# A whole two-layer transformer on one core: a half norm moved into the stream, three pairs of PSUM banks for latent attention's first chunks, and softmax totals turned before they are inverted

## The edit

1. The quantised layer of batch 0 after the second attention joins the list of norms that run spread over the stream; `norm_phase` is left with groups 2 and 3, batch 1. Behind its products it issues 30 matmuls whose result nobody reads.
2. The 26 VectorE pieces of a norm in the stream follow each other every 2, 1.5 and 2 steps instead of every step.
3. The row of softmax totals, which stands 32 times over in each block of 32 partitions, was inverted in four reciprocals of 128 columns. Now VectorE transposes it in 32x32 blocks, inverts one number of each 32, and transposes a broadcast of that back.
4. Latent attention's first 12 chunks use three pairs of banks in turn, its first small uses alternate between two banks, and the keys and values of batch 1 are made later.
5. `EARLY` of the other attentions is 10 instead of 8.

```diff
-def norm_phase(nc, m, a, dram):
+def norm_phase(nc, m, a, dram, first):
...
+                for n in range(WARM):
+                    nc.tensor.matmul(m.ps[:, 0, 0:P], m.ident[:], m.ident[:], start=True, stop=True)
+            for g in groups:
                 pe.wait_ge(normed[g % 2], normed_by(int(linear), g))
                 turn(g)
...
-        NORM_USES = {("turn", 0): 36, ("turn", 1): 38, ("line", 0): 40, ("line", 1): 42, ("turn", 2): 51, ("turn", 3): 53}
...
+        HALVES = (4, 3, 4)
+        def quantise_at(n, piece):
+            return 9 + piece * HALVES[n] // 2
...
-            if n + 1 < len(layers) and pair == PAIRS - 1:
+            if (n + 1 < len(layers) or b + 1 < B) and pair == PAIRS - 1:
                 norms.append((begins[i] + when(i)["out", 1], b, i))
...
-                v.reciprocal(a.inverse[:, cols], a.total[:, cols]).then_inc(inverted, 1)
+            def turn_total(i, s):
...
+                v.transpose(a.turned[:], a.total[:]).then_inc(total_turned, 1)
+            def invert(i, s):
...
+                v.reciprocal(a.inverses[:], a.turned[:].rearrange("p (b q) -> p b q", q=QB)[:, :, 0])\
+                    .then_inc(inverted, 1)
+            def spread_inverse(i, s):
...
+                v.transpose(a.inverse[:].rearrange("p (b q) -> p b q", q=QB),
+                            a.inverses[:].unsqueeze(2).to_broadcast([P, BANK // QB, QB])).then_inc(spread, 1)
...
+        chunk_banks = m.ps[:, 4:6, :], m.ps[:, 0:2, :], m.ps[:, 2:4, :]
...
+        EARLY = PER_STEP * LEAD
...
+            return chunk_banks[c % 3 if c < EARLY else 0]
...
-                 (("k", 0, 0, -14), ("k", 0, 1, -13), ("k", 1, 0, -9), ("v", 0, 0, -8), ("k", 1, 1, -7),
-                  ("v", 1, 0, -6))]
+                 (("k", 0, 0, -11), ("k", 0, 1, -6), ("v", 0, 0, -4), ("k", 1, 0, -2), ("k", 1, 1, 2), ("v", 1, 0, 8))]
...
+            return mix if n < EARLY_USES and n % 2 else small
...
             def chunk(c):
                 i, (s, pair, parts) = c // NC, chunks[c % NC]
-                if c >= 1:
+                if c >= EARLY:
                     pe.wait_ge(maxed, c)
+                elif c >= 3:
+                    pe.wait_ge(maxed, c - 2)
...
-        norm_phase(nc, m, a, dram)
+        norm_phase(nc, m, a, dram, first=GROUPS // B)
```

More of the change, by code:

```diff
@@ L313, in normed_by @@
         def normed_by(n, g):
-            return GROUPS // 2 * n + g // 2 + 1
+            return (GROUPS - first) // 2 * n + (g - first) // 2 + 1
+        groups, some_tiles, used = range(first, GROUPS), range(first * TPG, TILES), slice(first * TPG, TILES)
         @block.tensor
@@ L335, in _ @@
             if linear:
-                for pair in range(0, GROUPS, 2):
+                for pair in groups[::2]:
                     for g in (pair, pair + 1):
-                        pe.wait_ge(quantised, g + 1)
+                        pe.wait_ge(quantised, g - first + 1)
                         turn(g)
                     for g in (pair, pair + 1):
-                        pe.wait_ge(copied, g + 1)
+                        pe.wait_ge(copied, g - first + 1)
                         nc.tensor.matmul(m.ps[:, g, :], m.ones_row[:], m.ffn_bias[:], start=True, stop=False)
@@ L356, in measure @@
             def measure(add, n):
-                for g in range(GROUPS):
+                for g in groups:
                     tiles = slice(g * TPG, (g + 1) * TPG)
                     if add:
-                        dve.wait_ge(product, g + 1)
+                        dve.wait_ge(product, g - first + 1)
                         link(nc.vector.tensor_tensor(m.x[:, tiles, :], m.x[:, tiles, :],
@@ L365, in measure @@
                 link(last)
-                for t in range(TILES):
+                for t in some_tiles:
                     last = nc.vector.bn_aggr(mv[:, t, :], stats[:, t, :])
                 link(last)
-                nc.vector.tensor_scalar(var[:], mv[:, :, 1], EPS, None, ALU.add).then_inc(var_ready, 1)
+                nc.vector.tensor_scalar(var[:, used], mv[:, used, 1], EPS, None, ALU.add).then_inc(var_ready, 1)
                 dve.wait_ge(std_ready, n + 1)
-                link(nc.vector.reciprocal(rstd[:], var[:]))
-                nc.vector.scalar_tensor_tensor(shift[:], mv[:, :, 0], -1.0, rstd[:], ALU.mult, ALU.mult)\
+                link(nc.vector.reciprocal(rstd[:, used], var[:, used]))
+                nc.vector.scalar_tensor_tensor(shift[:, used], mv[:, used, 0], -1.0, rstd[:, used], ALU.mult, ALU.mult)\
                     .then_inc(shift_ready, 1)
@@ L382, in _ @@
             if linear:
-                for g in range(0, GROUPS, 2):
+                for g in groups[::2]:
                     normalise(g + 1)
@@ L390, in _ @@
                 measure(True, 1)
-            for g in range(1, GROUPS, 2):
+            for g in groups[1::2]:
                 normalise(g)
@@ L397, in _ @@
                 act.wait_ge(var_ready, n + 1)
-                nc.scalar.activation(var[:], var[:], ACT.Sqrt).then_inc(std_ready, 1)
+                nc.scalar.activation(var[:, used], var[:, used], ACT.Sqrt).then_inc(std_ready, 1)
                 act.wait_ge(shift_ready, n + 1)
-                for g in range(0, GROUPS, 2):
+                for g in groups[::2]:
                     if n:
-                        act.wait_ge(turned, g + 1)
+                        act.wait_ge(turned, g - first + 1)
                     for t in range(g * TPG, (g + 1) * TPG):
@@ L411, in _ @@
                             .then_inc(latent_copied, 1)
-                for g in range(GROUPS):
-                    act.wait_ge(turned, n * GROUPS + g + 1)
+                for g in groups:
+                    act.wait_ge(turned, n * len(groups) + g - first + 1)
                     nc.scalar.activation(m.xn_t[:, g * BANK:(g + 1) * BANK], m.ps[:, 4 + g, :], ACT.Copy)\
@@ L821, in _ @@
                     at = i * NS + when["total", s] + 1
-                    for quarter in range(QUARTERS):
-                        inverts_at[at + quarter] = (i, s, quarter)
-                    norms_at[at + QUARTERS] = (i, s)
+                    turns_at[at] = (i, s)
+                    inverts_at[at + 1] = (i, s)
+                    norms_at[at + 4] = (i, s)
             for g in range(BEGIN, LAST + 1):
@@ L910, in stream_phase @@
         chunk_banks = m.ps[:, 4:6, :], m.ps[:, 0:2, :], m.ps[:, 2:4, :]
-        EARLY = 8
+        EARLY = 10
         def chunk_ps(c):
@@ L987, in when, with norm_uses, norm_dve, norm_act @@
             return at
-        NORM_USES = {("turn", 0): 36, ("turn", 1): 38, ("line", 0): 40, ("line", 1): 42, ("turn", 2): 51, ("turn", 3): 53}
-        NORM_DVE = {("stats", 0): 2, ("stats", 1): 3, ("gather", 0): 5, ("invert", 0): 6, ("stats", 2): 42,
-                    ("stats", 3): 44, ("gather", 1): 45, ("invert", 1): 47} | {("quantise", n): 9 + n for n in range(26)}
-        NORM_ACT = {("root", 0): 5, ("even", 0): 7, ("even", 1): 8, ("root", 1): 46, ("even", 2): 48, ("even", 3): 49}
+        HALVES = (4, 3, 4)
+        def quantise_at(n, piece):
+            return 9 + piece * HALVES[n] // 2
+        def norm_uses(n):
+            at = quantise_at(n, 25)
+            return {("turn", 0): at + 2, ("turn", 1): at + 4, ("line", 0): at + 6, ("line", 1): at + 8,
+                    ("turn", 2): at + 17, ("turn", 3): at + 19}
+        def norm_dve(n):
+            at = quantise_at(n, 25)
+            return {("stats", 0): 2, ("stats", 1): 3, ("gather", 0): 5, ("invert", 0): 6, ("stats", 2): at + 8,
+                    ("stats", 3): at + 10, ("gather", 1): at + 11, ("invert", 1): at + 13} | \
+                {("quantise", piece): quantise_at(n, piece) for piece in range(26)}
+        def norm_act(n):
+            at = quantise_at(n, 25)
+            return {("root", 0): 5, ("even", 0): 7, ("even", 1): 8, ("root", 1): at + 12, ("even", 2): at + 14,
+                    ("even", 3): at + 15}
         uses = [(begins[i] + at, kind, i, part) for i in range(1, ITEMS) for (kind, part), at in when(i).items()]
@@ L1000, in stream_phase @@
         for i, (n, b, pair, _) in enumerate(items):
-            if n + 1 < len(layers) and pair == PAIRS - 1:
+            if (n + 1 < len(layers) or b + 1 < B) and pair == PAIRS - 1:
                 norms.append((begins[i] + when(i)["out", 1], b, i))
         uses += [(start + at, kind, n, part) for n, (start, _, _) in enumerate(norms)
-                 for (kind, part), at in NORM_USES.items()]
+                 for (kind, part), at in norm_uses(n).items()]
         uses.sort()
@@ L1010, in stream_phase @@
         for n, (start, _, _) in enumerate(norms):
-            for (kind, part), at in NORM_DVE.items():
+            for (kind, part), at in norm_dve(n).items():
                 dve_at.setdefault(start + at, []).append((kind, n, part))
-            for (kind, part), at in NORM_ACT.items():
+            for (kind, part), at in norm_act(n).items():
```

(45 more changed lines are left out.)

42 lines of the change are left out of this document (26 added, 16 removed).

## What the kernel has to compute

```python
x = x + _L0_attn_a_ref(_layernorm(x), ...)   # no mask, one key and value head for all 16 query heads
x = x + _L0_ffn_ref(_layernorm(x), ...)      # FP6 quantised blocks of 32, then x @ weight.T + bias
x = x + _L0_attn_b_ref(_layernorm(x), ...)   # causal, keys and values of each head
x = x + _L0_ffn_ref(_layernorm(x), ...)      # the same quantised linear layer again
x = x + _L1_attn_a_ref(_layernorm(x), ...)   # causal, keys and values from a latent of 32
x = x + _L1_ffn_ref(_layernorm(x), ...)      # 8 experts, top 2, and a shared one
x = x + _L1_attn_b_ref(_layernorm(x), ...)   # causal, with biases
x = x + _L1_ffn_ref(_layernorm(x), ...)
```

## Where the time went without the edit

| what | value |
|---|---|
| time, median of 3 | 2599.82 us |
| the profiled execution's own time | 2605.97 us |
| its span | 2604.2 us |
| TensorE (PE) busy | 2471.6 us, 95% |
| VectorE (DVE) busy | 1683.0 us, 65% |
| ScalarE (ACT) busy | 1209.6 us, 46% |
| GpSimd (POOL) busy | 1241.0 us, 48% |
| norm phase: first and last instruction begin | 1380.74 and 1433.74 us |
| latent phase: first matmul, first chunk | 1435.15 and 1450.77 us |
| clock granted to TensorE, 1380 to 1470 us | about half (0.50 to 0.59) |

### Profiler output for the unedited kernel

How to read it: one execution, slowest core, us unless ns; L and a number is a source line. 1 busy time by engine, 2 the same in 40 slices (tenths; PEclk the granted TensorE clock), 3 DMA queues, 4 the chain that set the end, 5 groups by cost and what they waited for, 6 DMA issues and landing times. The chain is left out here.

```text
span 2604.2 us, 48515 instructions
## 1 busy us (share of the span) xinstructions
PE 2471.6 (95%) x20021; PEld 1295.5 (50%) x20021; DVE 1683.0 (65%) x2161; ACT 1209.6 (46%) x1813; POOL 1241.0 (48%) x812
## 2 busy tenths in 40 slices
PE   7999999989999999999995799999989999999989
PEld 4444444334444444555553466666554555555545
DVE  5777767967756765666667366666455666666654
ACT  4544445445455445444542244444435554454531
POOL 4877767857775544555551000100005455555530
PEclk9999999999999999999995599999899999999989
DMA  2000000000000000000001100000000000000000
GB/s 83 1 1 1 1 1 1 1 1 1 1 1 1 1 1 1 1 1 1 1 1 22 33 3 3 3 3 3 1 1 1 1 1 1 1 1 1 1 1 17
DMA packets 18654, 13.01 MB, mean 5 GB/s; under 512 B 3074, under 2 KB 17795, under 8 KB 18308
## 3 DMA queue, kind: packets, MB, share of 16 engines
q1 hardware_dynamic: 18436, 9.92, 1.5%
HBM read 8.87 MB, written 1.05 MB: 4 GB/s over the span
## 5 line engine op out<-in xcount | busy, mean ns | idle before, releaser
L1471 POOL TENSOR_TENSOR sums<-sums,p 128x1024 f32<-128x1024 f32 (+3 forms) x384 | 816.7, 2127 | 371.1 <-PE ps L1123 330.1
L1311 DVE TENSOR_REDUCE half_max<-ps 128x2 f32<-128x1024 f32 (+3 forms) x384 | 441.4, 1151 | 312.4 <-PE ps L1102 299.7
L1212 ACT ACTIVATE p<-ps 128x1024 f32<-128x1024 f32 (+3 forms) x384 | 347.5, 917 | 220.2 <-PE ps L1079 161.3
L1076 PE MATMUL ps<-q,k 64*128 64x512 f32 (+3 forms) x1792 | 427.3, 555 | 0.0
L857 POOL TENSOR_TENSOR sums<-sums,p 128x1024 f32<-128x1024 f32 (+3 forms) x160 | 277.1, 1732 | 188.0 <-PE ps L621 171.7
L1123 PE MATMUL ps<-p,v 128*64 128x512 f32 (+3 forms) x1536 | 340.5, 558 | 0.0
L1079 PE MATMUL ps<-max_row,pick 64*128 64x512 f32 (+3 forms) x896 | 326.5, 725 | 0.0
L1332 DVE RECIPROCAL inverse<-total 128x128 f32<-128x128 f32 x256 | 240.6, 942 | 15.8 <-ACT total L1251 12.0
L1102 PE MATMUL ps<-k_near,q_near 64*128 64x512 f32 (+2 forms) x896 | 196.8, 436 | 29.5 <-DVE half_max L1311 27.8
L1693 ACT ACTIVATE p<-ps 128x2048 f32<-128x2048 f32 (+1 forms) x80 | 136.6, 1708 | 164.5 <-PE ps L1596 92.4
L773 DVE TENSOR_REDUCE half_max<-ps 128x2 f32<-128x1024 f32 (+3 forms) x128 | 128.9, 1009 | 109.3 <-PE ps L600 97.3
(11 more groups left out here) (284 smaller groups left out, 3977.7 us busy)
## 6 DMA issues: line engine op xcount, KB each, us to landing
q_w<-in_wq SPq DMA_DIRECT2D x3, 512.0 KB, 5.4
o_w<-in_wo SPq DMA_DIRECT2D x3, 512.0 KB, 7.1
x<-in_x SPq DMA_DIRECT2D x4, 256.0 KB, 4.7
k_w<-in_wk SPq DMA_DIRECT2D x2, 512.0 KB, 6.7
v_w<-in_wv SPq DMA_DIRECT2D x2, 512.0 KB, 7.9
out<-x SPq DMA_DIRECT2D x4, 256.0 KB, 2.3
p<-in_wq_t SPq DMA_DIRECT2D x1, 512.0 KB, 5.2
p<-in_w_out SPq DMA_DIRECT2D x1, 512.0 KB, 7.2
```

The lines of the kernel that those rows point to most:

```text
L1076: nc.tensor.matmul(out[:, head, 0:width], a.k[rows, owner(i) % 3, k * P:(k + 1) * P], a.q[rows, i % 3, s * BANK + lo:(s + 1) * BANK], star ...
L1212: act.activation(probabilities(g)[:, :, lo:BANK], score[g % 2][:, :, 0:BANK - lo], ACT.Exp)\
L1311: last = v.tensor_reduce(out, chunk_ps(c)[:, :, 0:hi - lo], AX.X, ALU.max, negate=True)
L1471: pool.tensor_tensor(sums, sums, probabilities(g)[:, :, lo:BANK], ALU.add).then_inc(summed, 1)
```

## Measured

New time over old: 0.9839, so faster.

The changed kernel takes 2558.25 us (median of 4 runs, 2550.36 to 2564.93) against 2600.9 us before (4 runs): ratio 0.9839, 95% interval 0.9802 to 0.9877, or 42.65 us less by the medians. The profiled execution is 46.3 us shorter in span (2557.9 against 2604.2 us).

| stage | before, us | after, us | change |
|---|---|---|---|
| opening and stream | 1380.8 | 1373.0 | -7.8 |
| norm phase | 54.3 | 39.2 | -15.1 |
| latent phase, first matmul to first scores | 44.2 | 22.0 | -22.2 |
| first scores to the experts' first matmul | 361.9 | 366.8 | +4.9 |
| experts, up to the last attention | 91.7 | 88.7 | -3.0 |

A forecast was written before the change was run, and what follows sets the result against it. TensorE was taken to bound the stream. The terms 18 + 6 - 11 + 10 + 16 + 6 = 45 us gave 2555 us, lowered to 2550 us for other idle time that may shrink; range 2525 to 2578 us.

The forecast's parts named there:

- Another 5 us: Whole kernel: some idle time elsewhere in the stream may shrink too, so 2550 us was said instead of 2555.
- Spacing of the norm pieces: Stream, 500 to 600 and 850 to 1000 us: wider spacing and cheaper inversions give back about 18 of 24 us.
- The cheaper inversions: Softmax totals: 1.6 us against four times 0.94, near 200 us of VectorE's time, only about 6 us of the end.
- The third norm in the stream: Norm added to the stream: costs TensorE some 8 us of turns and products and perhaps 3 us of waits.
- The norm phase: One quantisation round, 14 us, and about 3 us of sums and turns go; fillers cost some 7; net gain 10.
- the price of the fillers: Norm phase: 30 fillers take 8.24 us at full clock, about twice that at half clock, and cost some 7 us.
- The latent start: Latent phase, first matmul to first scores: 24 us instead of 44; 4 of the 20 come back as later keys and values.
- An earlier return to the full clock: Listed after the latent start: the full clock returning earlier gives about 6 us more.
- The way to the other side: No VectorE time or slow transposes: late maxima hold TensorE 50 us, fillers fail, 2620 us; slower by over 0.5% 0.03.

## Looking back

### Why the prediction was right, and where its sum was not

**The outcome.** Forecast were 2550 us, 2525 to 2578, and faster; measured were 2558.25 us and 42.65 us less, against 45 in the sum of the terms. Another 5 us had been taken off because idle time elsewhere in the stream might shrink; it did not, as TensorE's idle time fell by 2.2 us from 45 to 500 us and grew by 2.7 us from 600 to 850 us. Two causes carry the measured gain, and runs show them: with the latent phase alone put back the kernel took 2573.48 us (15.2 us more), and with the norm pieces (VectorE's 26 pieces of each quantised layer) alone back at every step it took 2575.72 us (17.5 us more). Together that is 33 of the 43 us. Three other parts (the half norm moved, the fillers, the cheaper inversions), put back alone, moved the time by less than 5 us each, which the runs cannot settle. `EARLY` 10 was not put back alone; the last attention with its experts took 670.0 us with it and the old reciprocals, against 671.3 us before.

**Spacing of the norm pieces: 18 us forecast, together with cheaper inversions.** Right in size. The order of VectorE's work is fixed, so a row maximum behind a piece comes late, and TensorE cannot make the next chunk. TensorE waited 21.8 us for maxima before, 13.0 us after, and 23.5 us with the pieces back at every step. With spacing and cheaper inversions but the third norm left out of the stream, the stream ended 21.8 us earlier than before: 13.0 us of it are idle time of TensorE, and 8.8 us are busy time of the same number of matmuls, with a granted clock of 0.99 and not 0.93 from 850 to 1000 us. The forecast gave the spacing and the cheaper inversions one sum; most of the idle time goes to the spacing, as the kernel before with only wider spacing lost 9.7 us of it. That kernel took 2587.34 us, 13.4 us less, but only 8.3 us of its gain lie in the stream; 6.6 us lie in the latent phase, whose program was unchanged and whose clock differed. The 17.5 us above hold the third norm's pieces too. How much of the clock's share the spacing causes is not shown: three executions of one stream program with equal idle time ended up to 4.9 us apart.

**The cheaper inversions: 6 us forecast.** About right: with the four reciprocals alone put back it took 2562.64 us, 4.4 us more, which the spread of the runs does not settle. Transposes and small reciprocal take 1.66 us, where 1.6 us was estimated, against 3.77 us. VectorE lost 172 us of busy time for that small gain, since it was not the engine that sets the end. The Trainium skill (VectorE: DVE Perf Modes, "The three transpose paths") says that VectorE transposes blocks of 32x32 only; that limit fits this use, as each total stands 32 times over in a block and one column of each turned block holds all that is needed. For 128x128 in bf16 it states 311 ns; here 128x512 in float32 took 701 to 711 ns.

**The third norm in the stream (batch 0's second quantised layer): 11 us of cost forecast, 14.0 us measured.** With both batches back in the norm phase the stream ended at 1359.0 us and not at 1373.0. The idle part was mis-sized, 7.6 us where 3 were forecast: beside late maxima TensorE also waited for the one bank that the norm's turns share with the other small products. The work itself came to about 6.3 us of busy time, where 8 were forecast.

**The norm phase: 10 us of net gain forecast, 15.1 us measured.** The 14 us for a round of quantisation and 3 us for sums and turns stand: without the fillers the phase took 37.1 us, 17.2 us less than before. The step that failed is the price of the fillers. The opening's 8.24 us was read as their price at full clock, and doubled because the norm phase runs at half. But the opening's fillers too began at the slower pace: there as here, the first 14 instructions followed each other every 0.21 us and the others every 0.11 us. In the norm phase they took 8.24 us once more, the granted clock rising from 0.50 to 1.00 (from 1.2 to 2.4 GHz) 2.8 us after their start. An estimate from the two paces is 6.7 us for all 60 instructions at full clock and 12.8 us at half. Without the fillers the norm phase was 2.1 us shorter, where 7 us had been forecast as their cost. The Trainium skill (TensorE: Matmul & The Clock Gate, "Part 1: The HAM clock gate") says that the slow clock is the default and that activity releases it. The trace agrees, as the clock rose under the fillers.

So the half norm as a whole, 15.5 us off the norm phase for 14.0 us onto the stream, is worth 1.5 us by the profile and 4.4 us by the times. The forecast had it at 6 us (17 us saved, 11 us paid), so its gain is hardly there.

**The latent start: 20 us, of which 4 come back as later keys and values, forecast; 22.2 us shorter, of which 4.9 come back, measured.** Right, also in its mechanism, but both measured numbers hold some of the clock. With the latent phase put back the start took 40.1 us, so banks and order are worth 18.1 us of it. With one pair of banks TensorE waited 9.8 us for maxima in that stretch even though it began at full clock, with three pairs 1.4 us. Waits of 3.3 us for copies out of the one small bank went as well, and TensorE had 6.5 us less to do, mostly as the keys and values of the second batch no longer come first. The other 4 us are not shown to come from this change or from the fillers: the kernel before with only the spacing changed also took 40.2 us there instead of 44.2 us, at a full clock in its first 9 us. The stretch behind the first scores took 357.2 us with the latent phase put back and 360.7 or 360.8 us in three kernels with the new one, so the later keys and values cost about 3.5 us. The 366.8 us of the changed kernel hold a spell at half clock besides, from 1476 to 1490 us.

**An earlier return to the full clock: 6 us forecast, none measured.** This step failed. The clock did return, at 1404.4 us, but after a stretch in which TensorE was busy 5.14 of 8 us it fell again and stayed at half from about 1418 to 1438 us. Without the fillers the latent start took 25.6 us instead of 22.0, the norm phase 37.1 instead of 39.2, and the kernel 2557.77 us, the same time within what the runs can show.

**The way to the other side** (no VectorE time for the third norm in causal steps, transposes over 1.9 us each, fillers that do not bring the clock back, 2620 us) did not come about: transposes took 0.70 and 0.71 us, and VectorE was busy 59% of the stretch with the third norm. The total came out near 45 us because errors cancelled: the clock's 6 us missing and 3 us more for the third norm, against 5 us more in the norm phase and some more in the latent start. That part is luck.

### What to carry to other kernels

Background work on an engine with a fixed order is paid by its density beside the deadline and not by the engine's busy share: running the same pieces every 1.5 to 2 steps instead of every step gave 13 to 18 us, while taking 10% of all VectorE work away gave about 4, which the runs do not settle. Work moved from a bare phase into a pipeline whose bottleneck it also uses is only moved; count the bottleneck's own share of it, and the waits for shared buffers, before counting it as hidden. Where a pipeline starts with nothing to do, idle banks of later stages let its first steps overlap, and what the first steps don't need belongs behind them. Before a row is used as the price of an instruction at full clock, look at its pace from window to window.

### What the runs showed of the hardware that was not expected

- Thirty filler matmuls of 128x128 took 8.24 us both in the opening and in the norm phase, as both began at the slower pace: 14 of the 60 instructions started in the first 2.8 us, 0.21 us apart, and the others followed 0.11 us apart once the clock had risen.
- The full clock they won was lost again within 17 us of the start of the fillers, with TensorE busy 5.14 of 8 us in between, and came back only after some 20 us in which it was busy 18.65 of 20 us (12.00 of 12, then 6.65 of 8). The runs do not show which gap let it fall.
- The granted clock is not the same from one execution to the next of the same code: one stream program with equal idle time ended at 1373.0, 1377.6 and 1377.9 us, and one latent start took 44.2 us in one kernel and 40.2 us in another.
- VectorE's transposes of 32x32 blocks took 701 ns for 128x512 float32, and 711 ns with an input that was broadcast 32 times, so the broadcast cost next to nothing. A reciprocal of 128x128 took 942 ns, more than a transpose of four times as many elements; one of 128x16 took 248 ns.
